# A fused four-layer graph network on one core: layer 1's bias moves from a TensorE product to VectorE

## The diff under test

The bias tile becomes f32 and holds 64 times the bias in every partition (layer 1 works on activations scaled by 64, and the PSUM sum carries a further 64). The matmul with ones is gone, and so is the splitting of the bias into halves. VectorE reads the finished sum from PSUM, scales it, adds the bias and writes hr1; ScalarE applies the relu to hr1 in place. TensorE's next use of the bank waits on VectorE's instruction, where it waited on ScalarE's.

```diff
-        bias1 = sb("bias1", [P, D], F16)
-        ones1 = sb("ones1", [P, P], F16)
+        bias1 = sb("bias1", [P, D])
...
 # ScalarE
                 if (g := at(s, MIX1)) is not None:
-                    wait(act, tz_done, g + 1)
-                    wait(act, res_done[1], g - 1)
-                    sc.activation(hr1[:, g % 2, :], b_l1[:, 0:D], ACT.Relu, scale=1.0 / SCALE).then_inc(relu1_done, 1)
+                    wait(act, h1_done, g + 1)
+                    sc.activation(hr1[:, g % 2, :], hr1[:, g % 2, :], ACT.Relu).then_inc(relu1_done, 1)
...
 # VectorE, preparation
                     v.tensor_scalar(bias1[:], bcast[:, 3 * D:4 * D], SCALE, None, ALU.mult).then_inc(bias_ready, 1)
-                    dve.wait_ge(bias_ready, 2)
-                    v.tensor_copy(prod[P // 2:P, :], bias1[P // 2:P, :]).then_inc(bias_ready, 1)
-                    dve.wait_ge(bias_ready, 3)
-                    v.scalar_tensor_tensor(out=bias1[P // 2:P, :], in0=bcast[P // 2:P, 3 * D:4 * D],
-                                           scalar=SCALE, in1=prod[P // 2:P, :], op0=ALU.mult,
-                                           op1=ALU.subtract).then_inc(bias_ready, 1)
...
 # VectorE, each step, after sj and si (L712 to L716), ahead of L723, L730 and the rest
+                if (g := at(s, MIX1)) is not None:
+                    dve.wait_ge(tz_done, g + 1)
+                    if g == 0:
+                        dve.wait_ge(bias_ready, 2)
+                    wait(dve, res_done[1], g - 1)
+                    v.scalar_tensor_tensor(out=hr1[:, g % 2, :], in0=b_l1[:, 0:D], scalar=1.0 / SCALE, in1=bias1[:],
+                                           op0=ALU.mult, op1=ALU.add).then_inc(h1_done, 1)
...
 # TensorE
-                    wait(pe, relu1_done, g)
-                    if g == 0:
-                        pe.wait_ge(bias_ready, 4)
-                        pe.wait_ge(const_ready, 2)
-                    times_x(b_l1[:], lambda h, c: xt1[:, g % 2, h, c * P:(c + 1) * P], w1, 0, 2 * D)
-                    mm(b_l1[:, 0:D], ones1[:], bias1[:], start=False, stop=False, skip_group_check=True)\
+                    wait(pe, h1_done, g)
+                    times_x(b_l1[:], lambda h, c: xt1[:, g % 2, h, c * P:(c + 1) * P], w1, 0, 2 * D)\
                         .then_inc(xwa_done, 1)
```

More of the change, by code:

```diff
@@ L247, in gnn_stack @@
         tz_done = sem("tz_done")
+        h1_done = sem("h1_done")
         relu1_done = sem("relu1_done")
@@ L518, in _ @@
             v = nc.vector
-            v.memset(ones1[:], 1.0).then_inc(const_ready, 1)
             v.memset(mean_w[:], 1.0 / D).then_inc(const_ready, 1)
@@ L802, in prepare @@
                     pe.wait_ge(w2_loaded, 32)
-                    pe.wait_ge(const_ready, 2)
+                    pe.wait_ge(const_ready, 1)
                     for c in range(C):
```

## The program it belongs to

```python
transition = alpha_matrix / (jnp.sum(alpha_matrix, axis=-1, keepdims=True) + 1e-12)
H = jnp.zeros(X.shape[:-1] + (d,), dtype=X.dtype)
Xk = X
for k in range(Wk.shape[0]):                 # three steps
    H = H + Xk @ Wk[k] + bk[k]
    Xk = jnp.einsum('bij,bjd->bid', transition, Xk)
return jax.nn.relu(H)
...
x = _layernorm(x + L1(x, adj, ...), axis=-1)
```

## The kernel as it stood

| | |
|---|---|
| time, median of 3 runs | 654.43 us (647.65 to 656.11) |
| profiled execution | 654.12 us, span 652.3 us, mean granted TensorE clock 0.965 |
| PE (TensorE matmul) busy | 597.8 us, 92% |
| PEld (TensorE weight load) busy | 418.7 us, 64% |
| DVE (VectorE) busy | 482.4 us, 74% |
| ACT (ScalarE) busy | 420.3 us, 64% |
| POOL (GpSimd) busy | 209.5 us, 32% |
| chain that ended last | PE 82%, DVE 6%, issue 4%, ACT 3%; L934 (the bias matmul) 1% |
| from 240 to 320 us | PE 79.86 of 80 us, DVE 64.80, ACT 58.92, POOL 29.21 |
| L456 ACT relu from PSUM, x64 | 24.6 us, 384 ns each |

### One profiled run, no edit

The page is one execution under the profiler, slowest core; times in us unless marked ns, Lnnn a source line. Parts: engine busy times, 40 slices in busy tenths (PEclk is TensorE's granted clock), DMA queues, the critical chain, the costliest instruction groups (busy, mean ns, idle before and its releaser), DMA issues.

```text
span 652.3 us, 14849 instructions
## 1 busy us (share of the span) xinstructions
PE 597.8 (92%) x4304; PEld 418.7 (64%) x4304; DVE 482.4 (74%) x2148; ACT 420.3 (64%) x1255; POOL 209.5 (32%) x270
## 2 busy tenths in 40 slices
PE   3688899999999999999999999999999999888763
PEld 1245455667677777777777777777777777666541
DVE  3555667777777778787878787887878787788654
ACT  2435767677777777777777777777777767653221
POOL 1214333333333434343333333343434342321011
PEclk9779999999999999999999999999999999999775
DMA  9912020202020203011030303000000000000012
GB/s 257 316 49 81 1 82 2 82 2 82 1 83 2 82 18 98 18 53 62 19 98 17 98 2 97 18 17 19 16 19 18 18 18 18 18 23 28 33 35 79
DMA packets 46015, 33.89 MB, mean 52 GB/s; under 512 B 1777, under 2 KB 45681, under 8 KB 45937
## 3 DMA queue, kind: packets, MB, share of 16 engines
q1 hardware_dynamic: 45392, 32.41, 16.6%
q10 hardware_dynamic: 544, 0.52, 0.3%
HBM read 24.54 MB, written 8.39 MB: 50 GB/s over the span
## 4 chain that ended last, share of the span: by engine, by line
PE 82%; DVE 6%; issue 4%; ACT 3%; DMA 1%; POOL 1%; SPq 1%; POOLq 0%; ACTq 0%
PE bank L826 55%; PE bank L860 5%; PE bank L891 4%; PE bank L946 4%; PE bank L877 2%; PE bank L966 2%; PE bank L855 2%; PE bank L899 2%; PE bank L951 2%; DMA adj<-in_L_gnn_Wk 1%; DVE x L671 1%; PE bank L934 1%; PE bank L915 1%; POOL rstd L363 1%; PE bank L927 1%
## 5 line engine op out<-in xcount | busy, mean ns | idle before, releaser
L826 PE MATMUL bank<-w_hi,xt 128*128 128x256 f16 (+3 forms) x1792 | 415.9, 302 | 17.1 <-DVE x L671 5.1
L826 PE MATMUL bank<-w_lo,xt 128*128 128x512 f16 (+3 forms) x896 | 267.4, 302 | 0.0
L826 PEld LDWEIGHTS bank<-w_hi,xt 128*128 128x128 f16 x1792 | 175.3, 100 | 95.6 <-issue 22.0
L605 DVE BATCH_NORM_STATS2 bst<-x 128x6 f32<-128x256 f32 x256 | 99.7, 412 | 10.9 <-POOL x L392 9.5
L826 PEld LDWEIGHTS bank<-w_lo,xt 128*128 128x128 f16 x896 | 89.0, 99 | 29.2 <-issue 1.3
L363 POOL TENSOR_TENSOR rstd<-veps,minus_half 128x4 f32<-128x4 f32 x64 | 65.0, 1016 | 121.2 <-DVE veps L622 97.5
L392 POOL TENSOR_TENSOR x<-x,hr 128x256 f32<-128x256 f32 x64 | 46.7, 730 | 122.8 <-ACT hr L513 122.8
L381 POOL TENSOR_TENSOR x<-x,hr 128x256 f32<-128x256 f32 x64 | 47.3, 739 | 109.2 <-ACT hr L456 107.4
L671 DVE SCALAR_TENSOR_TENSOR x<-bank,pcol,x 128x256 f32<-128x256 f32 x128 | 61.6, 482 | 27.3 <-PE bank L826 26.5
L385 POOL TENSOR_TENSOR lo<-x,hi 128x256 f16<-128x256 f32 x64 | 47.5, 742 | 82.1 <-ACT hi L490 82.1
L447 ACT ACTIVATE y<-bank 128x256 f32<-128x256 f32 x64 | 24.6, 384 | 48.3 <-PE bank L826 48.3
(11 more groups left out here) (120 smaller groups left out, 1115.8 us busy)
## 6 DMA issues: line engine op xcount, KB each, us to landing
xt_f<-in_x_t SPq DMA_DIRECT2D x16, 512.0 KB, 4.9
x<-in_x SPq DMA_DIRECT2D x16, 512.0 KB, 5.8
out_x<-x SPq DMA_DIRECT2D x32, 256.0 KB, 2.1
adj<-in_adj SPq DMA_DIRECT2D x16, 256.0 KB, 3.1
adj<-in_L_gnn_Wk SPq DMA_DIRECT2D x3, 256.0 KB, 9.0
x<-in_L_gnn_W ACTq DMA_DIRECT2D x2, 256.0 KB, 5.0
adj<-in_L_gnn_Wqk SPq DMA_DIRECT2D x1, 512.0 KB, 5.7
x<-in_L_gnn_bk SPq DMA_DIRECT2D x1, 384.0 KB, 8.1
```

What stands on the lines that cost most here:

```text
L605: v.bn_stats(bst[:, n, g % 4, :], x[:, g, :]).then_inc(stat_done[n], 1)
L826: m = mm(dst, left(a), right(b), start=first and n == 0, stop=last and n == 2, skip_group_check=True)
```

## Expected

The prediction took TensorE, busy 92% of the span, to set the end. 43 graphs losing about 0.45 us (19 us) against 21 gaining 0.11 us (2 us) made net +17 us, 671 us, range 656 to 686.

## On the chip

Change in run time: +2.2%.

The kernel after took 668.05 us (median of 4 runs, 664.43 to 675.27), the kernel before 652.95 us in the runs beside it (647.65 to 656.11). One of the four runs after, the one of 675.27 us, is over 1.5% above the fastest and is left out of the ratio. That ratio is 1.0221, with a 95% interval of 1.0124 to 1.0318: slower by 15 us between the medians, while the interval leaves open whether it is by over 2%. The profiled execution of the kernel after took 664.43 us, with a span of 662.6 us and a mean granted clock of 0.982.

What follows compares the result with a forecast made beforehand.

Steps and rivals of the forecast that it cites:

- The removed product gives 7 us at most: On TensorE, one bias matmul fewer per graph: 0.11 us each, so 64 graphs give back 7 us at most.
- The pass takes 0.48 us, and all that follows comes 0.5 us later: On VectorE, an added 128 x 256 pass from PSUM of 0.48 us; relu, lk, ex, alpha and tn come about 0.5 us later.
- The 22 early graphs lose 0.45 us each: Steps 6 to 27, where TensorE already waits for tn: 22 graphs each lose about 0.45 us.
- Of the later graphs, half lose 0.45 us and half gain 0.11: Of 42 later graphs, 21 lose about 0.45 us waiting for tn; 21 with slack gain 0.11 us, 2 us in all.
- the bare hop: From tn's end to TensorE's transpose in one step: 0.16 us, taken as about the hop itself, so without slack.
- The sum: Whole kernel: 43 graphs lose 19 us, 21 gain 2 us; net +17 us, 671 us.
- The other side: Rival: idle time near the relu swallows the delay, the whole 7 us counts, 647 us; chance of within 2% 0.36.

## Review

### Why the prediction was right: the relu held up the attention chain

**The main cause.** TensorE is slower because it now waits for tn, the normalised attention matrix of the graph behind. The relu has to wait for the new VectorE pass, and ScalarE works in order, so lk and ex behind it come later, and with them alpha, tn and the transpose that TensorE makes of it. TensorE's and its weight load's waits for tn rose from 9.7 us (8.4 + 1.3) to 50.4 us (35.0 + 15.4). Four steady steps, measured by the transposes of tn of graphs 23 and 55, took 35.85 us against 35.02 before. With the relu alone moved below ex on ScalarE, VectorE's pass and the missing product kept, the waits fell to 13.1 us, four steps to 34.42 us, and the kernel took 649.73 us instead of 668.05. That move also kept GpSimd's lo from lengthening a VectorE instruction ahead of tn, which can account for about 0.8 of the 1.43 us gained in four steps. The run without this second effect points the same way: with the relu alone delayed, by a second ScalarE pass in the kernel before, four steps took 35.83 us and the kernel 666.54 us, with waits for tn of 20.4 us. That kernel keeps the bias product. The changed kernel with a product of that shape put back took 35.97 and 671.38 us, so the delay alone makes 0.81 of the 0.95 us in four steps and 13.8 of the 18.6 us in all, and what makes the rest was not tried.

**The removed product gives 7 us at most.** Right as a bound. Taken out by itself it brought the kernel from 652.75 to 646.41 us, with a gain in four steady steps of 0.30 us where four products are 0.44, and of nothing in the first 20 graphs (158.34 us against 158.56). In the changed kernel still less of it is left: putting a product of that shape back cost 0.12 us in four steps.

**The pass takes 0.48 us, and all that follows comes 0.5 us later (0.45 in the sum).** The mechanism was right, the size a little high. The pass took 0.424 us. Counted from the start of the z product, the one that the relu's sum waits for, the relu moved from 0.63 to 1.09 us, and tn from 3.92 to 4.35, so 0.43 us later.

**The 22 early graphs lose 0.45 us each.** Right. The first 20 took 158.56 us before and 167.42 after, 0.44 us more each. In nearly all of them the transpose started 0.05 to 0.07 us after tn ended, before as after, so tn paced them already and every delay of it counted in full.

**Of the later graphs, half lose 0.45 us and half gain 0.11.** Nearly right in the sum, wrong in one part. This came to 0.17 us a step ((0.45 - 0.11) / 2), and measured were 0.84 / 4 = 0.21. The intervals between transposes in a group of four were 9.05, 8.46, 8.56 and 8.94 us, and are 9.14, 8.79, 8.51 and 9.39. The second and the fourth, whose transposes had followed tn by 0.16 and 0.27 us, lost 0.33 and 0.45; the 0.16 that the prediction took for the bare hop held 0.10 to spare, since a transpose that waits follows tn by 0.06. The first and the third, with slack, changed by +0.09 and -0.05 where -0.11 each was booked. The step of the prediction that failed is this gain of 0.11. The slack itself sufficed: the transposes that had followed tn by 0.58 and 0.69 us now follow by 0.10 and 0.21, and no matmul of TensorE stands idle for tn ahead of them. The product's 0.11 us was taken off these steps as well, and two things that the prediction put at nothing gave it back. These are TensorE's rows of one step in the kernel after, from the transpose that waited for tn, with the product L961 of the step before it:

```profile
321.50 0.41 PE L961 MATMUL bank<-qk,ant 128*128 128x64 f32 x2
...
329.56 0.33 PE L946 MATMUL bank<-ident,tn 128*128 128x128 f32 x1 [0.16 <-DVE tn L765]
329.73 0.27 PE L825 MATMUL bank<-w_hi,xt 128*128 128x256 f16 x1
...
331.11 0.41 PE L961 MATMUL bank<-qk,ant 128*128 128x64 f32 x2 [0.23 <-ACT pexp L426]
```

And the same in the kernel before:

```profile
315.09 0.41 PE L966 MATMUL bank<-qk,ant 128*128 128x64 f32 x2
...
322.92 0.27 PE L951 MATMUL bank<-ident,tn 128*128 128x128 f32 x1
323.03 0.27 PE L826 MATMUL bank<-w_hi,xt 128*128 128x256 f16 x1
...
324.25 0.41 PE L966 MATMUL bank<-qk,ant 128*128 128x64 f32 x2
```

First, the matmul behind a transpose that had to wait for tn starts 0.17 us after it (329.73 - 329.56), where it was 0.11 (323.03 - 322.92). That takes 0.06 us from both steps with slack, each of which follows a transpose that waited. Second, L961 comes later because it stands behind ScalarE's pexp, the exponentials of the softmax rows. In the step shown L961 starts 1.55 us after the transpose, and 1.33 before; in the step ahead of it, one of those short of slack, 1.34 us after the transpose at 320.16 and 1.10 before (315.09 - 313.99), which is why that step lost the whole 0.45 us in spite of its 0.27. In the waits of the kernel after from 220 to 510 us:

```profile
PE bank L961 <- ACT pexp L426: 1.9, 8, 0.2
```

It comes 8 times, about 0.2 us each; in the old kernel's waits of that stretch it does not appear. Taking the product alone out of the old kernel already cost part of the gain in the same two intervals: they became shorter by 0.03 and 0.05 us, the other two by 0.11.

**The sum.** Predicted was +17 us and 671 us; measured +15.1 us beside the kernel's own runs (668.05 - 652.95). Between the first and the last transpose of tn the two traces differ by 18.2 us (548.80 - 530.61). The stretch ahead of the first is 5.3 us shorter in the changed kernel's trace (36.38 us, 41.71 before) and that behind the last 2.6 us shorter, so that the two profiled executions are only 10.3 us apart (662.6 - 652.3); the medians differ by more. Ahead of the first transpose the three kernels with the f32 bias took 36.4, 38.1 and 39.7 us, the three with the bias in halves 39.4, 41.7 and 42.2. The change takes two VectorE instructions out of this preparation. But the clock differs as well: in the old kernel's trace the granted clock was 0.67 of 2.4 GHz between 20 and 40 us, between its two levels on average, and in the changed kernel's 0.89 to 0.94. Which of the two made the difference was not tried. Behind the last transpose the three kernels with the late relu took 77.3 to 77.4 us and the other three 78.6 to 80.4, so that part goes with the delay; how was not followed up.

**The other side.** The rival was that the idle time around the relu would swallow the delay. It did not happen: ScalarE's wait ahead of the relu grew from 40.0 to 69.5 us, and its followers moved with it.

### What to carry to other kernels

An instruction moved from the engine that sets the pace to one with idle time is worth its duration only if nothing on the way back to the first engine waits for it. Look at what stands behind the consumer in its engine's order: here it was the attention chain, which had nothing to do with the bias, and one move of that consumer in the list gave back 18 us, a part of it because the move also put GpSimd's lo behind L758. A saving on the waiting engine and a delay on the awaited one are taken from the same slack; here 0.43 + 0.11 us just fitted into the 0.58 and 0.69 that there were. Even where the slack suffices, ask what else the later engine feeds (here pexp) before the saving is booked.

### What the runs showed of the hardware

L758, a VectorE instruction with two inputs from SBUF, took twice as long when GpSimd's lo had begun before it. Two neighbouring steps of the kernel after, from its timeline:

```profile
310.45 0.80 POOL L385 TENSOR_TENSOR lo<-x,hi 128x256 f16<-128x256 f32 x1 [1.16 <-ACT hi L489]
...
310.63 0.76 DVE L758 SCALAR_TENSOR_TENSOR ams<-ant,ms,ams 128x128 f16<-128x128 f32 x1
...
319.41 0.35 DVE L758 SCALAR_TENSOR_TENSOR ams<-ant,ms,ams 128x128 f16<-128x128 f32 x1
```

L758 took 0.76 us while GpSimd's lo ran and 0.35 in the next step, where it did not, and it stands in the chain just ahead of tn. The order decides, and not the overlap. Over the 64 steps of this kernel it took 0.76 to 0.79 us in the 34 where lo had begun first, and 0.33 to 0.35 in the 30 others, in 5 of which lo began some 0.14 us after it and ran beside it. In those 5, tn behind it, which reads one tile from SBUF, took 0.69 to 0.70 us where it mostly takes 0.27. With the relu moved below ex, lo never began first, and L758 took 0.34 to 0.36 us each time; in 6 of its steps L758 began 0.52 us after another GpSimd pass had and ended 0.15 us after it, without being lengthened. The old kernel's trace alternates in the same way, and these 0.41 us are most of the 0.53 us by which the slack of tn differed between the two steps that the prediction looked at (0.69 - 0.16). By the Trainium skill, page "SBUF — State Buffer", section "Summary: rules for kernel authors", when a VectorE operation with two SBUF inputs meets a GpSimd one that reads SBUF, the later of the two waits until the first is done; the 0.76 us beside GpSimd's 0.80, and the part that the order plays, agree with that. L758 ended 0.14 us after lo did (311.39 against 311.25) and not a full 0.35, in a profile that places GpSimd's spans only roughly. The new pass, with one input from PSUM and one from SBUF, took 0.423 to 0.426 us in all 64 steps.
